# Value products one step later, weights split during the attention, and maxima of 1024 columns over two pairs of banks

## The diff under test

- Scores have two single banks instead of three. Maxima have two pairs of banks instead of three single ones: two products fill a pair, and one reduction takes 1024 columns.
- The value products of a group come one step later in TensorE's list (LAG 3 instead of 2); all small operations that follow the sums of four units come three steps later.
- GpSimd loads and splits one of the 24 weight pieces in each of the first 24 units of the attention, instead of all of them from the end of the first stage on.
- In the first stage ScalarE normalises the tokens (scale and shift per token, the shift made by VectorE) instead of GpSimd, the sums of the value weights are waited for only ahead of the value projection, and the stack of head 1 is loaded ahead of the second sequence's parts.

```diff
-LAG = 2
+LAG = 3
-TAIL = 66
+TAIL = 69
...
+            if b == 0:
+                sp.wait_ge(parts_written[0], 16 * 4 * 3)
+                load_stack(sp, parts_d, q_st, k_st, 1, stack_landed)
...
-        def normalise(g):
-            pool.wait_ge(mv_done, g + 1)
-            pool.wait_ge(rstd_done, g + 1)
-            for j in range(4 * g, 4 * g + 4):
-                last = nc.gpsimd.tensor_scalar(xs[:, j, :], xs[:, j, :], mv[:, j, 0:1], rstd[:, j:j + 1],
-                                               ALU.subtract, ALU.mult)
-            last.then_inc(xhat_done, 1)
...
+        def normalise(g):
+            act.wait_ge(rstd_done, g + 1)
+            act.wait_ge(shift_done, g + 1)
+            for j in range(4 * g, 4 * g + 4):
+                last = nc.scalar.activation(xs[:, j, :], xs[:, j, :], ACT.Identity, bias=shift[:, j:j + 1],
+                                            scale=rstd[:, j:j + 1])
+            last.then_inc(xhat_done, 1)
...
+        def shifts(g):
+            dve.wait_ge(rstd_done, g + 1)
+            nc.vector.scalar_tensor_tensor(out=shift[:, 4 * g:4 * g + 4], in0=mv[:, 4 * g:4 * g + 4, 0], scalar=-1.0,
+                                           in1=rstd[:, 4 * g:4 * g + 4], op0=ALU.mult, op1=ALU.mult
+                                           ).then_inc(shift_done, 1)
...
-            if i == -1:
+            if i == 0:
 
                 dve.wait_ge(wv_landed, 32)
...
-                pe.wait_ge(sums_done, 1)
             pe.wait_ge(xt_done, g + 1)
...
+            if g == 0:
+                pe.wait_ge(sums_done, 1)
...
-    bank = [ctx.enter_context(nc.psum_tensor(f"bank{i}", [P, 512], F32)) for i in range(8)]
+    bank = [ctx.enter_context(nc.psum_tensor(f"bank{i}", [P, 512], F32)) for i in range(2)]
+    pair = [ctx.enter_context(nc.psum_tensor(f"pair{i}", [P, 2, 512], F32)) for i in range(2)]
+    bank += [pair[i][:, k] for i in range(2) for k in range(2)]
+    bank += [ctx.enter_context(nc.psum_tensor(f"bank{i}", [P, 512], F32)) for i in (6, 7)]
...
-    ps_s, ps_m, ps_o, ps_x = bank[0:3], bank[3:6], bank[6], bank[7]
+    ps_s, ps_o, ps_x = bank[0:2], bank[6], bank[7]
...
-        sp.wait_ge(done["parts"][0], 16 * 4 * 3)
-        load_head(1)
...
-            if s >= 3:
-                pe.wait_ge(max_done, s - 2)
+            if s % 2 == 0 and k >= 2:
+                pe.wait_ge(max_done, k - 1)
...
-            nc.tensor.matmul(ps_m[s % 3][:], q_st[rows, buf, q:q + P], k_st[rows, buf, 512 * j:512 * j + 512],
+            nc.tensor.matmul(pair[k % 2][:, s % 2], q_st[rows, buf, q:q + P], k_st[rows, buf, 512 * j:512 * j + 512],
...
-            if s >= 3:
-                pe.wait_ge(probs_done, s - 2)
+            if s >= 2:
+                pe.wait_ge(probs_done, s - 1)
...
-            nc.tensor.matmul(ps_s[s % 3][:], k_st[rows, buf, P * t:P * t + P], q_st[rows, buf, q:q + 512],
+            nc.tensor.matmul(ps_s[s % 2][:], k_st[rows, buf, P * t:P * t + P], q_st[rows, buf, q:q + 512],
...
         def max_reduce(s):
             u = s // UNIT
+            if s % 2 == 0:
+                return
             dve.wait_ge(max_ps, s + 1)
-            if s % UNIT == 0 and u >= 2:
+            if s % UNIT == 1 and u >= 2:
                 dve.wait_ge(fold_done, u - 1)
-            c, j = s % UNIT // 4, s % 4
-            vec.tensor_reduce(blockmax[:, u % 2, c, j:j + 1], ps_m[s % 3][:], AX.X, ALU.max).then_inc(max_done, 1)
+            c, j = s % UNIT // 4, s % 4 // 2
+            vec.tensor_reduce(blockmax[:, u % 2, c, j:j + 1], pair[s // 2 % 2][:].rearrange("p a b -> p (a b)"),
+                              AX.X, ALU.max).then_inc(max_done, 1)
...
-        load(0)
-        for i in range(3 * EXPERTS):
-            if i + 1 < 3 * EXPERTS:
-                load(i + 1)
-            split(i)
         for s in range(STEPS + DRAIN):
             pairs_at(pair_steps, s)
+            i = s // UNIT
+            if s % UNIT == 0 and i < 3 * EXPERTS:
+                pool.wait_ge(score_ps, max(s, 1))
+                load(i)
+            if s % UNIT == UNIT // 2 and i < 3 * EXPERTS:
+                split(i)
```

More of the change, by code:

```diff
@@ L120, in setup_programs @@
     rstd = sb("rstd", [P, TILES])
+    shift = sb("shift", [P, TILES])
     part = [[sb(f"part{w}{i}", [P, BATCH, SEQ], F32R) for i in range(2)] for w in "qk"]
@@ L128, in setup_programs @@
     keep_landed = sem("keep_landed")
-    sums_done, stats_done, mv_done, ve_done = sem("sums_done"), sem("stats_done"), sem("mv_done"), sem("ve_done")
+    sums_done, shift_done, stats_done, mv_done, ve_done = sem("sums_done"), sem("shift_done"), sem("stats_done"), sem("mv_done"), sem("ve_done")
     rstd_done, xhat_done, tr_done, xt_done = sem("rstd_done"), sem("xhat_done"), sem("tr_done"), sem("xt_done")
@@ L224, in setup_gpsimd @@
             rsqrt(g)
-            normalise(g)
         constants()
@@ L265, in setup_scalar @@
             in_groups(query_high, i - 1)
+            in_groups(normalise, i + 2)
             in_groups(key_high, i - 1)
@@ L317, in setup_vector @@
         for i in range(-3, GROUPS + 1):
+            in_groups(shifts, i + 2)
             in_groups(statistics, i + 3)
@@ L407, in sem @@
         return nc.alloc_semaphore(name=name)
-    bank = [ctx.enter_context(nc.psum_tensor(f"bank{i}", [P, 512], F32)) for i in range(8)]
+    bank = [ctx.enter_context(nc.psum_tensor(f"bank{i}", [P, 512], F32)) for i in range(2)]
+    pair = [ctx.enter_context(nc.psum_tensor(f"pair{i}", [P, 2, 512], F32)) for i in range(2)]
+    bank += [pair[i][:, k] for i in range(2) for k in range(2)]
+    bank += [ctx.enter_context(nc.psum_tensor(f"bank{i}", [P, 512], F32)) for i in (6, 7)]
     vh = sb("vh", [P, BATCH, HEADS, KEYB, VC])
-    blockmax = sb("blockmax", [P, 2, 8, 4])
+    blockmax = sb("blockmax", [P, 2, 8, 2])
     rowmax = sb("rowmax", [P, 32])
@@ L632, in max_block @@
                 pe.wait_ge(stack_landed[h % STACKS], STACK_SEM * (h // STACKS + 1) + direct)
+            k = s // 2
             if s == 0:
                 pe.wait_ge(done["xt"], GROUPS)
+                pe.wait_ge(done["k"], GROUPS)
             if s == 2:
                 pe.wait_ge(done["v"], GROUPS)
-            if s >= 3:
-                pe.wait_ge(max_done, s - 2)
+            if s % 2 == 0 and k >= 2:
+                pe.wait_ge(max_done, k - 1)
             q = UQ * half + P * c
             rows, buf = stack_rows(h, 0, ROWS)
-            nc.tensor.matmul(ps_m[s % 3][:], q_st[rows, buf, q:q + P], k_st[rows, buf, 512 * j:512 * j + 512],
+            nc.tensor.matmul(pair[k % 2][:, s % 2], q_st[rows, buf, q:q + P], k_st[rows, buf, 512 * j:512 * j + 512],
                              start=True, stop=True, tile_position=(HALF * (h % 2), 0)).then_inc(max_ps, 1)
@@ L691, in pair_products @@
                 last.then_inc(S["o_turned"], 1)
-            if t == 23:
+            if t == 26:
                 pe.wait_ge(S["xhat_done"], f + 1)
@@ L696, in pair_products @@
                 last.then_inc(S["xt_ps"], 1)
-            if t == 27:
+            if t == 30:
                 pe.wait_ge(S["xt_done"], f + 1)
@@ L702, in pair_products @@
                 last.then_inc(S["logit_ps"], 1)
-            if t == 39:
+            if t == 42:
                 pe.wait_ge(S["hits_done"], f + 1)
@@ L726, in turn_in @@
             if b == 0:
-                pe.wait_ge(max_done, STEPS)
+                pe.wait_ge(max_done, STEPS // 2)
             else:
@@ L816, in exponential @@
                 act.wait_ge(pv_done, g - PROBS + 1)
-            nc.scalar.activation(probs[:, g % PROBS, j, :], ps_s[s % 3][:], ACT.Exp).then_inc(probs_done, 1)
+            nc.scalar.activation(probs[:, g % PROBS, j, :], ps_s[s % 2][:], ACT.Exp).then_inc(probs_done, 1)
         def copy_sums(u):
@@ L827, in pair_steps @@
         def pair_steps(f, t):
-            if t == 24:
+            if t == 27:
                 act.wait_ge(S["xt_ps"], f + 1)
@@ L832, in pair_steps @@
                 nc.scalar.activation(xt_sb[:], ps_x[:], ACT.Copy).then_inc(S["xt_done"], 1)
-            if t == 35:
+            if t == 38:
                 act.wait_ge(S["gap_done"], f + 1)
@@ L914, in row_maxima @@
             if step == 0:
-                dve.wait_ge(max_done, UNIT * u + UNIT)
+                dve.wait_ge(max_done, (UNIT * u + UNIT) // 2)
                 if u > 0:
@@ L971, in pair_steps @@
                 vec.tensor_copy(x_row[:, par, :, D], tok[:, f, :])
-            if t == 28:
+            if t == 31:
                 after("logit_ps", f + 1)
@@ L975, in pair_steps @@
                    bg_b[:].unsqueeze(1).to_broadcast([P, 4, EXPERTS]), ALU.add).then_inc(S["route_step"], 1)
-            if t == 29:
+            if t == 32:
                 routed(6)
@@ L980, in pair_steps @@
                 tt(sel1[:], logits[:], per_tile(top1), ALU.is_equal).then_inc(S["route_step"], 1)
-            if t == 30:
+            if t == 33:
                 routed(8)
@@ L985, in pair_steps @@
```

(57 more changed lines are left out.)

## What the kernel has to compute

```python
xn = (x - mu) * jax.lax.rsqrt(var + LN_EPS) * gamma + beta
q = (xn @ Wq + bq).reshape(B, S, H, dk).transpose(0, 2, 1, 3)
k = (xn @ Wk + bk).reshape(B, S, H, dk).transpose(0, 2, 1, 3)
v = (xn @ Wv + bv).reshape(B, S, H, D).transpose(0, 2, 1, 3)
scores = jnp.einsum('bhsd,bhtd->bhst', q, k) / jnp.sqrt(jnp.asarray(dk, x.dtype))
p = jax.nn.softmax(scores, axis=-1)
att = jnp.einsum('bhst,bhtd->bhsd', p, v)
out = att.reshape(S, B, D, H).sum(axis=-1).reshape(B, S, D)
...
gate_logits = x @ Wg + bg
top_vals, top_idx = jax.lax.top_k(gate_logits, TOP_K)
...
h = jnp.einsum('td,edh->eth', xf, W0) + b0[:, None, :]
g = jax.nn.silu(jnp.einsum('td,edh->eth', xf, W1) + b1[:, None, :])
y = jnp.einsum('eth,ehd->etd', h * g, W2) + b2[:, None, :]
out = jnp.einsum('te,etd->td', combine.reshape(n * s, NUM_EXPERTS), y)
```

## Where the time went without the edit

| | before |
|---|---|
| median of 3 executions | 1164.93 us (1164.64 to 1169.49) |
| profiled execution, its own time | 1166.96 us |
| span of the profiled execution | 1164.3 us |
| busy TensorE / VectorE / ScalarE / GpSimd | 1017.6 / 920.3 / 710.7 / 318.5 us |
| maxima (VectorE, 1024 reductions of 512 columns) | 647.4 us busy, 118.9 us idle before them |
| exponentials (ScalarE, 1024) | 537.9 us busy, 295.4 us idle before them |
| chain that ended last: TensorE / VectorE / SyncE's queue / ScalarE | 61% / 13% / 7% / 6% |

### One profiled run, no edit

How to read it: one execution, slowest core, us unless ns; L and a number is a source line. 1 busy time by engine, 2 the same in 40 slices (tenths; PEclk the granted TensorE clock), 3 DMA queues, 4 the chain that set the end, 5 groups by cost and what they waited for, 6 DMA issues and landing times.

```text
span 1164.3 us, 21107 instructions
## 1 busy us (share of the span) xinstructions
PE 1017.6 (87%) x7511; PEld 568.0 (49%) x7511; DVE 920.3 (79%) x2090; ACT 710.7 (61%) x1335; POOL 318.5 (27%) x372
## 2 busy tenths in 40 slices
PE   5781999999989999998998999999898899999990
PEld 3430444444444444444444444444444667777770
DVE  6680789888898989989888898988860887777773
ACT  3300577667767766766776676677677656666650
POOL 8735553120012012013001201200210364444441
PEclk9855699999999999999999999999899999999995
DMA  4766662131122122012212302200213467766646
GB/s 136 192 206 199 210 214 97 35 99 35 28 76 66 22 83 64 3 29 92 50 28 76 65 7 93 62 10 2 80 34 129 130 221 277 224 216 215 214 136 232
DMA packets 68775, 127.66 MB, mean 110 GB/s; under 512 B 16438, under 2 KB 40958, under 8 KB 64062
## 3 DMA queue, kind: packets, MB, share of 16 engines
q1 hardware_dynamic: 56750, 95.84, 27.5%
q0 software_dynamic: 10368, 29.24, 7.5%
q10 hardware_dynamic: 1552, 1.23, 0.3%
HBM read 72.30 MB, written 52.86 MB: 108 GB/s over the span
## 4 chain that ended last, share of the span: by engine, by line
PE 61%; DVE 13%; SPq 7%; ACT 6%; issue 6%; POOL 4%; DMA 2%; ACTq 0%; POOLq 0%; DVEq 0%
PE bank L659 19%; PE bank L673 18%; PE bank L641 7%; DVE blockmax L909 6%; ACT probs L817 6%; PE bank L718 5%; PE bank L719 4%; PE bank L720 4%; SPq L168 3%; POOL x_row L1277 2%; SPq L537 1%; DVE hid_l L1154 1%; DVE hid L1147 1%; DMA x_in<-y_scratch 1%; DMA bv_b<-in_L_attn_bv_dram 1%
## 5 line engine op out<-in xcount | busy, mean ns | idle before, releaser
L909 DVE TENSOR_REDUCE blockmax<-bank 128x1 f32<-128x512 f32 x1024 | 647.4, 681 | 118.9 <-PE bank L641 117.7
L817 ACT ACTIVATE probs<-bank 128x512 f32<-128x512 f32 x1024 | 537.9, 603 | 295.4 <-PE bank L659 292.9
L659 PE MATMUL bank<-q_st,k_st 50*128 50x512 f32 x1024 | 390.5, 449 | 54.9 <-DMA q_st<-m_parts 29.6
L641 PE MATMUL bank<-k_st,q_st 48*128 48x512 f32 x1024 | 415.3, 469 | 24.8 <-DVE blockmax L909 18.5
L659 PEld LDWEIGHTS bank<-q_st,k_st 50*128 50x128 f32 x1024 | 176.3, 189 | 245.9 <-ACT probs L817 175.4
L673 PE MATMUL bank<-probs,vh 128*17 128x256 f32 x4096 | 277.0, 389 | 2.3 <-ACT probs L817 0.9
L641 PEld LDWEIGHTS bank<-k_st,q_st 48*128 48x128 f32 x1024 | 183.9, 194 | 83.3 <-DVE blockmax L909 67.4
L673 PEld LDWEIGHTS bank<-probs,vh 128*17 128x17 f32 x4096 | 95.3, 97 | 127.6 <-ACT probs L817 39.5
L1269 POOL TENSOR_TENSOR x_res<-att,x_in 128x512 f32<-128x512 f32 x8 | 10.3, 1282 | 446.1 <-DVE att L954 446.1
L1295 POOL DMA_INDIRECT y_scratch<-y_row,to_row x92 | 98.7, 1073 | 121.1 <-DVE y_row L1188 98.0
L1285 POOL DMA_INDIRECT sorted_scratch<-x_row,slot_i x64 | 63.6, 993 | 149.4 <-DVE slot_i L1038 132.0
(11 more groups left out here) (174 smaller groups left out, 728.7 us busy)
## 6 DMA issues: line engine op xcount, KB each, us to landing
w_sb<-w_scratch SPq DMA_DIRECT2D x23, 1024.0 KB, 6.9
sorted_scratch<-blank SPq DMA_DIRECT2D x8, 2112.0 KB, 7.4
w_scratch<-w_hl POOLq DMA_DIRECT2D x24, 512.0 KB, 7.4
w_sb<-w_scratch SPq DMA_DIRECT2D x23, 512.0 KB, 3.7
w_raw<-in_L_ffn_W_dram POOLq DMA_DIRECT2D x24, 256.0 KB, 7.7
x_sb<-sorted_scratch SPq DMA_DIRECT2D x23, 264.0 KB, 3.6
q_st<-m_parts SPq DMA_DIRECT2D x256, 1.0 KB
q_st<-parts_scratch SPq DMA_DIRECT2D x15, 256.0 KB
```

What stands on the lines that cost most here:

```text
L641: nc.tensor.matmul(ps_m[s % 3][:], q_st[rows, buf, q:q + P], k_st[rows, buf, 512 * j:512 * j + 512], start=True, stop=True, tile_position= ...
L659: nc.tensor.matmul(ps_s[s % 3][:], k_st[rows, buf, P * t:P * t + P], q_st[rows, buf, q:q + 512], start=True, stop=True, tile_position=(HAL ...
L817: nc.scalar.activation(probs[:, g % PROBS, j, :], ps_s[s % 3][:], ACT.Exp).then_inc(probs_done, 1)
L909: vec.tensor_reduce(blockmax[:, u % 2, c, j:j + 1], ps_m[s % 3][:], AX.X, ALU.max).then_inc(max_done, 1)
```

## Measured

Run time went up by 12.6%.

The changed kernel takes 1318.2 us (median of 4), against 1166.7 us for the kernel before: a ratio of 1.126, 95% interval 1.117 to 1.135. It is slower by about 13%. The profiled execution has a span of 1317.8 us at a granted TensorE clock of 0.878 of full speed; before it was 1164.3 us at 0.946.

A forecast was written before the change was run, and what follows sets the result against it. The prediction took the attention to be bound by a closed loop of waits round the value products, not one full engine. It summed 1165 + 64 - 20 - 27 = 1182 us, range 1130 to 1222 us.

The forecast's parts named there:

- Two score banks instead of three: Attention: a score waits for the exponential two steps before, adding 0.22 us of TensorE; loop of 2.95 us, before 2.73.
- Value products between the two halves of a pair: Attention: the maxima close a second loop through value products and a 1024-column reduction, 3.17 us.
- 64 us for the attention: Attention: 0.25 us more per group of four steps, 64 us in 256 groups.
- 20 us given back by VectorE's small work: Attention: about 20 us regained, a guess, because VectorE's small work finds more room.
- 27 us from the start: Start: weights leave, parts and first maxima reach memory earlier, normalising moves to ScalarE; an estimated 27 us saved.
- The strongest way to the other side: Attention and start: loops fold into unseen slack, group stays 2.73 us, both gains come; about 1120 us; chance of faster 0.35.

## Review

### Why the prediction was right in direction and wrong in size

The main cause of the 13%: the eight PSUM banks, the buffers that TensorE writes its products to, were divided anew, and with that two loops of waits closed round TensorE's value products, one through two score banks and one through the pairs of maxima, between whose halves the value products now stood. With three banks for scores and three for maxima put back, and all the rest left as changed, the kernel took 1156.9 us, 1.1% less than the kernel before; with the new division it took 1318.2 us.

- **Two score banks instead of three.** The forecast was that a score now waits for the exponential two steps before and that the value products, which stand behind it in TensorE's order, wait with it: 2.95 instead of 2.73 us for a group of four steps. This is right. With this one change in the kernel before, the usual group was 3.09 us and the kernel took 1242.5 us, 6.5% more. The size was 0.14 us short: 0.22 us had been put down for TensorE's step between the wait and the value products, plus 0.17 us of latency, 0.39 us in all; the trace shows 0.44 us there, and two exponentials that take 1.14 us instead of 1.04.
- **Value products between the two halves of a pair.** The forecast described this loop too: value products, second half, a reduction of 1024 columns, first half of the pair two later, value products. It gave it 3.17 us, and that was nearly right: most groups at full clock took 3.26 us, with the reduction 1.55 us after the value products (1.56 had been put down), 1.21 us for it and 0.50 instead of 0.39 us back to the value products. It is shown to be this loop: with the value products one step earlier, behind a complete pair, the group fell to 3.08 us and the kernel to 1218.3 us; with the same banks reduced one by one, 512 columns each, the group was 3.10 us.
- **The step that failed is the term of the sum: 64 us for the attention.** The longer of two loops that share the value products sets the pace, so by the forecast's own 3.17 us the group would have been 0.44 us longer, 113 us in 256 groups; the text took 0.25 us, close to the shorter loop, and gave no reason. The usual group was in fact longer by 0.53 us, and the attention, from first to last exponential, by 172.2 us. About 107 of these, by estimate, were lost at full clock, in the main to the loops (groups of 3.44 instead of 3.02 us on average); with its own longer loop and the 20 us given back the forecast would have stood at 93 us there.
- **The clock was left out.** This is the other part of the miss, about 65 us. Before, TensorE was granted its full 2.4 GHz nearly throughout the attention, with 36 us at 1.2 GHz; after, it had 247 us at 1.2 GHz: at the attention's start, as before, then in stretches where finished tokens are turned and routed, and in the last 55 us, when no more maxima are made. A group at the lower level takes 4.71 us instead of 3.26. All four kernels with two score banks lost more clock in the attention (means 0.87 to 0.95) than the three with three banks (0.96 to 0.98), but what makes the clock fall was not isolated. Two kernels with the same usual group of 3.1 us took 1220.1 and 1250.6 us in their profiled executions, with 79 and 140 us at the lower level.
- **20 us given back by VectorE's small work.** A guess, and about right in size. In the kernel before with two score banks the usual group is 0.36 us longer, 92 us in 256 groups, but the average group at full clock only 0.25 us, 64 us: 28 us given back. In the changed kernel it is 136 us by the usual group against 107. That VectorE's small work is what found the room was not shown by itself.
- **27 us from the start.** The first score came 20.3 us sooner, a little less than forecast. The forecast took it for net gain, and that failed in part. With the first stage, the place of the weights and the later small operations alone changed, the kernel took 1163.9 us against 1168.2 (ratio 0.996, interval to 1.0005); with the value products one step later as well it took 1156.9 us, 12 us less than before. While GpSimd splits weights, the first of these two ran at a clock of 0.95 and did 132 instead of 138 ScalarE instructions in 100 us; whether the splits cause this was not isolated.

The strongest way to the other side, that both loops fold into slack and the group stays at 2.73 us, did not come: the old group had its slack in VectorE (0.24 us), and none in the loop round the value products.

The changed kernel's wider reductions did what they were made for, 617.8 instead of 647.4 us of VectorE's time. But VectorE alone did not set the pace: the price of the 30 us was the third score bank and the freedom of every single maximum bank to come free by itself.

### What to carry to other kernels

Before banks are joined or moved from one stream to another, draw the loop through the instruction that all streams share in order (here the value products), and price every closed path with the start-to-start times of a usual group; the longest one sets the pace, and it is the one to put into the sum. Count the groups before one is called usual: here two lengths, 3.26 and 3.46 us, stand side by side.

A wider instruction can cost more than it saves when the loop needs both of its buffers back: 30 us saved on VectorE here came with a loop of 3.26 us. Where an in-order engine has work to place among double-buffered products, put it behind a complete buffer, not between its halves: here that alone was worth 100 us, about half of it, by estimate, through the clock, and the same wide reductions then left the group at 3.08 us, no longer than narrow ones did (3.09 us).

### What the runs showed of the hardware that was not expected

TensorE's granted clock differed between orders of the same work at nearly the same busy time: between 200 and 800 us it was busy for 535.8 us at a clock of 0.93 in one kernel and for 532.5 us at 1.00 in another, so the busy time of the page did not tell whether the clock would hold. Nor did a short stretch: 0.97 of 2 us of work left it at 1.00 in the kernel before, and in the changed kernel it fell behind 1.43 of 2 us. At the lower level the same 16 records of value products take 1.91 us instead of 1.06, and a group of four steps 4.71 us instead of 3.26.

One reduction of 1024 columns took 1.22 us; four of 512 back to back took 2.48 us, 0.62 each, so joining two saved 0.02 us of occupied time a pair in a full run of them, and not the 0.14 us that two durations of 0.68 us suggest.
